# A four-layer graph network: exponents spread to partitions by DMA, a scattered first layer, a normalisation on other engines

**Trace summary.** One profiled execution on the slowest core, in us unless ns is written; L12 is line 12 of the kernel. 1 busy time (PEld: TensorE's weight loads), 2 busy tenths in 40 slices (PEclk: granted clock), 3 DMA queues, 4 the chain that ended last, 5 costly groups with the idle time before them and its releaser, 6 DMA issues. The chain is left out here.

```text
span 6965.5 us, 88840 instructions
## 1 busy us (share of the span) xinstructions
PE 4888.6 (70%) x19614; PEld 2964.4 (43%) x19614; DVE 5122.3 (74%) x11199; ACT 2772.7 (40%) x6048; POOL 4346.3 (62%) x4068
## 2 busy tenths in 40 slices
PE   7899829999988878656755775777777689990000
PEld 2444414444447767545653222333333576760000
DVE  8777756666656664695477998676666569998999
ACT  0688702222235553101203776455555323332333
POOL 0566613434347767676676776566665667777776
PEclk9999959999999989768977888988888799995555
DMA  0222212222236667676676887222221576765665
GB/s 3 38 40 40 36 56 75 81 75 81 75 110 227 227 202 226 188 199 192 203 228 222 305 304 270 63 70 70 70 70 60 167 212 226 228 217 214 237 229 202
DMA packets 590944, 1051.97 MB, mean 151 GB/s; under 512 B 173742, under 2 KB 424401, under 8 KB 590852
## 3 DMA queue, kind: packets, MB, share of 16 engines
q10 hardware_dynamic: 202512, 410.18, 16.0%
q1 hardware_dynamic: 225420, 327.63, 15.8%
q0 software_dynamic: 162928, 313.25, 15.7%
HBM read 710.13 MB, written 438.84 MB: 165 GB/s over the span
## 5 line engine op out<-in xcount | busy, mean ns | idle before, releaser
L1554 POOL DMA_INDIRECT node_g<-sums,node_idx x1173 | 1283.2, 1094 | 453.2 <-issue 351.3
L818 POOL DMA_INDIRECT hyp_rows<-sums,hyp_meta x588 | 620.3, 1055 | 249.4 <-issue 165.6
L879 DVE TENSOR_TENSOR_SCAN hyp_acc<-hyp_keep,hyp_acc,hyp_turn 128x512 f32<-128x512 bf16 x392 | 480.3, 1267 | 381.7 <-PE hyp_turn L837 381.7
L1044 POOL DMA_INDIRECT att_src_rows<-in_x_dram,att_meta x196 | 206.5, 1054 | 526.7 <-DMA att_reset<-reset 432.3
L837 PE MATMUL hyp_turn<-ident,hyp_rows 128*128 128x128 f32 x1568 | 270.3, 328 | 375.8 <-DMA hyp_rows<-sums,hyp_meta 315.6
L930 ACT ACTIVATE hyp_res<-hyp_row,hyp_meta 128x256 f32<-128x256 f32 x392 | 164.2, 470 | 702.9 <-PE hyp_row L850 702.9
L1894 POOL DMA_INDIRECT nodes<-gat_dst_rows,gat_meta x196 | 246.0, 1255 | 300.0 <-ACT gat_dst_rows L2033 249.6
L1585 PE MATMUL node_y<-w_Ws,node_x_T 128*128 128x256 f32 x1564 | 377.9, 402 | 75.9 <-DVE node_res L1707 75.9
L837 PEld LDWEIGHTS hyp_turn<-ident,hyp_rows 128*128 128x128 f32 x1568 | 216.6, 168 | 437.6 <-DMA hyp_rows<-sums,hyp_meta 312.1
L1664 ACT ACTIVATE node_res<-node_res,node_shift,node_rstd 128x256 f32<-128x256 f32 (+1 forms) x782 | 398.1, 593 | 1.6 <-DVE node_shift L1749 1.6
L850 PE MATMUL hyp_row<-w_W,hyp_acc 128*128 128x256 f32 x1568 | 365.2, 388 | 0.0
(11 more groups left out here) (393 smaller groups left out, 14028.2 us busy)
## 6 DMA issues: line engine op xcount, KB each, us to landing
sums<-hyp_res ACTq DMA_DIRECT2D x196, 512.0 KB, 3.7
nodes<-node_res ACTq DMA_DIRECT2D x130, 768.0 KB
node_x<-nodes SPq DMA_DIRECT2D x130, 768.0 KB
node_x<-in_x_dram SPq DMA_DIRECT2D x65, 768.0 KB
nodes<-node_twice ACTq DMA_DIRECT2D x65, 768.0 KB, 4.8
rooted<-node_res ACTq DMA_DIRECT2D x65, 768.0 KB
final_x<-nodes SPq DMA_DIRECT2D x65, 768.0 KB
final_y<-rooted SPq DMA_DIRECT2D x65, 768.0 KB
```

The lines of the kernel that those rows point to most:

```text
L818: pool.indirect_dma_start(out=rows[u][:, t, :], out_offset=None, in_=table, in_offset=bass.IndirectOffsetOnAxis(ap=meta[u][:, IDX + t:IDX ...
L879: dve.tensor_tensor_scan(acc[u][:, h, :], keep[u][:], turn_ps[u % WB][:, h, :], acc[(u - 1) % SL][:, h, CH - 1:CH], ALU.mult, ALU.add).the ...
L1554: pool.indirect_dma_start(out=g_in[u][0:parts, j, :], out_offset=None, in_=sums, in_offset=bass.IndirectOffsetOnAxis(ap=idx[u][0:parts, j: ...
```

**Timings so far.**

| what | value |
|---|---|
| time, median of 3 runs | 6967.52 us (6964.39 to 6969.81) |
| the profiled execution's own time | 6967.52 us |
| its span in the trace | 6965.5 us |
| TensorE, matmuls | 4888.6 us busy (70%) |
| VectorE | 5122.3 us busy (74%) |
| ScalarE | 2772.7 us busy (40%) |
| GpSimd | 4346.3 us busy (62%) |
| mean granted TensorE clock | 0.859 of full speed |
| DMA | 1051.97 MB, mean 151 GB/s |

**Task.**

```python
def L0(x, edge_index, Wq, bq, Wk, bk, Wv, bv, Ws, bs):          # 8 heads of 32
    q, k, v = x @ Wq + bq, x @ Wk + bk, x @ Wv + bv             # (n, H, C)
    alpha = einsum('ehc,ehc->eh', q[dst], k[src]) / sqrt(C)
    ex = exp(alpha - segment_max(alpha, dst)[dst])
    attn = ex / segment_sum(ex, dst)[dst]
    return segment_sum(v[src] * attn[:, :, None], dst) + x @ Ws + bs

def L2(x, edge_index, W, att):                                  # 4 heads of 64
    Wh = (x @ W.T).reshape(n, H, C)
    e = leaky_relu(e_src[src] + e_dst[dst], 0.2)                # two small products with att
    ex = exp(e - segment_max(e, dst)[dst])
    return elu(segment_sum(ex / segment_sum(ex, dst)[dst] * Wh[src], dst))

def L3(x, edge_weight, W_rel, b_rel, W_root, gamma, beta, ...):
    out = segment_sum(x[src] * edge_weight, dst) @ W_rel.T + b_rel + x @ W_root.T
    out = relu((out - out.mean(0)) * rsqrt(out.var(0) + EPS) * gamma + beta)
    return relu(out + x)

x = layernorm(x + L0(x));  x = layernorm(x + L1(x))
x = layernorm(x + L2(x));  x = layernorm(x + L3(x))
```

**Patch.** Both attentions: the matmuls that spread the exponents are gone. After the exponentials SyncE issues two DMAs per chunk, from the heads' 8 (or 4) SBUF partitions to all 128, 512 KB each (128 x 1024 float32), into a buffer of two chunks. The scan for the maximum adds its reset after the maximum, and both differences come from one gap by two minima with zero. The order on every engine is looser: the steps of one iteration belong to chunks up to nine apart. In the second attention, and on SyncE in the first, the loop over the chunks is written out in full.

First layer: the attention, now `dot_pass`, scatters its finished rows to the nodes, in a table `delta`. ScalarE's DMA queue fills that table with the bias while the sort counts, and node0 loads it with plain DMAs in place of the indirect ones. The separate addition of the bias `bs` is gone (it is joined to the value's bias).

Final pass: the rows are turned by TensorE so that the batch norm's coefficients stand per partition; ScalarE applies scale, shift and relu in one operation; TensorE turns the result back, and VectorE adds the residual from PSUM. GpSimd does nothing there.

```diff
+                    for j in range(G):
+                        act.dma_start(fill_rows[:, j, :], fill_with.partition_broadcast(P)).then_inc(s_fill_in, 16)
+                    act.wait_ge(s_fill_in, 16 * G)
+
+                    def fill(g, u, turn, parts, tiles):
+                        act.dma_start(node_rows(filled_table, g, parts, tiles), fill_rows[0:parts, 0:tiles, :]
+                                      ).then_inc(s_filled, 16)
+                    groups(act, 1, fill)
...
+                    sp.wait_ge(s_filled, 16 * (NG + 1))
...
+                def scatter(c, u, turn):
+                    pool.wait_ge(put_in[u].sem, put_in[u].at(turn))
+                    pool.wait_ge(divided.sem, divided.at(c))
+                    pool.sem_inc(beat, 1)
+                    for t in range(TPC):
+                        pool.indirect_dma_start(
+                            out=out, out_offset=bass.IndirectOffsetOnAxis(ap=put[u][:, t:t + 1], axis=0),
+                            in_=res[u][:, t, :], in_offset=None, bounds_check=last, oob_is_err=False
+                        ).then_inc(sent[u].sem, 16)
...
+                def load(c, u, turn):
                     sp.wait_ge(turned.sem, turned.at(c - SL))
                     sp.wait_ge(maxed.sem, maxed.at(c - SL))
                     sp.dma_start(meta[u][:], k.meta["dst"][:, bass.ds(c, 1), :].rearrange("p a w -> p (a w)")
                                  ).then_inc(loaded[u].sem, 16)
                     sp.dma_start(reset[u][:], k.reset[bass.ds(c * CH, CH)].partition_broadcast(heads)
                                  ).then_inc(loaded[u].sem, 16)
-                rounds(sp, NCH, SL, chunk)
+
+                def load_put(c, u, turn):
+                    if later(turn):
+                        sp.wait_ge(sent[u].sem, sent[u].at(turn - 1))
+                    sp.dma_start(put[u][:], k.meta["dst"][:, bass.ds(c, 1), PUT:PUT + TPC].rearrange("p a w -> p (a w)")
+                                 ).then_inc(put_in[u].sem, 16)
+
+                def spread_heads(c, u, turn):
+                    sp.wait_ge(exped.sem, exped.at(c))
+                    sp.wait_ge(ran.sem, ran.at(c - NEAR))
+                    for h in range(H):
+                        sp.dma_start(
+                            spread[u % NEAR][:, h, :, :].rearrange("p s c -> p (s c)"),
+                            expo[u % NEAR][h * HPP:(h + 1) * HPP].rearrange("n s c -> n (s c)").unsqueeze(1)
+                            .to_broadcast([HPP, CPH, 2 * CH])).then_inc(spread_in[u].sem, 16)
+
+                written_out(SL, (0, load), (-5, spread_heads), (-6, load_put))
...
-                def spread_half(c, u, h):
-                    at = slice(h * P, (h + 1) * P)
-                    if h == 0:
-                        pe.wait_ge(exped.sem, exped.at(c))
-                        pe.wait_ge(divided.sem, divided.at(c - 1))
-                    else:
-                        pe.wait_ge(parted.sem, parted.at(c, h))
-                        pe.wait_ge(ran.sem, ran.at(c, h))
-                    pe.matmul(back_ps[0][:], sel_T[:, at], expo[u][:, 1, :], start=True, stop=True)
-                    pe.matmul(back_ps[1][:], sel_T[:, at], expo[u][:, 0, :], start=True, stop=True).then_inc(spread.sem, 1)
...
+                chunks(pe, SL, (0, turn_src), (-1, scores), (0, turn_dst), (-1, partial(values, half=0)),
+                       (-1, partial(values, half=1)), (-3, partial(turn_back, n=0)), (0, partial(ask, half=0)),
+                       (0, partial(key, half=0)), (0, partial(ask, half=1)), (0, partial(key, half=1)),
+                       (-3, partial(turn_back, n=1)), (-2, turn_denominators))
...
                 def exponents(c, u, turn):
-                    before = (u - 1) % SL
+                    now, before = u % NEAR, (u - 1) % NEAR
                     dve.wait_ge(scored.sem, scored.at(c))
...
                     dve.wait_ge(loaded[u].sem, loaded[u].at(turn))
                     dve.wait_ge(maxed.sem, maxed.at(c - 1))
-                    dve.tensor_copy(top_m[u][:, 0:1], top_m[before][:, CH:CH + 1])
-                    dve.tensor_tensor_scan(top_m[u][:, 1:CH + 1], reset[u][:], scores, top_m[before][:, CH:CH + 1],
-                                           ALU.add, ALU.max).then_inc(maxed.sem, 1)
-                    dve.wait_ge(maxed.sem, maxed.at(c, 1))
-                    dve.tensor_tensor(shifted[:], top_m[u][:, 0:CH], reset[u][:], ALU.add).then_inc(maxed.sem, 1)
-                    dve.wait_ge(exped.sem, exped.at(c - SL))
-                    dve.tensor_tensor(diff[u][:, 1, :], scores, top_m[u][:, 1:CH + 1], ALU.subtract).then_inc(diffed.sem, 1)
+                    dve.tensor_copy(top_m[now][:, 0:1], top_m[before][:, CH:CH + 1])
+                    dve.tensor_tensor_scan(top_m[now][:, 1:CH + 1], score_ps[0:heads, :], reset[u][:],
+                                           top_m[before][:, CH:CH + 1], ALU.max, ALU.add).then_inc(maxed.sem, 1)
                     dve.wait_ge(maxed.sem, maxed.at(c))
-                    dve.tensor_tensor(diff[u][:, 0, :], shifted[:], top_m[u][:, 1:CH + 1], ALU.subtract
-                                      ).then_inc(diffed.sem, 1)
...
+                    dve.wait_ge(diffed.sem, diffed.at(c - 1))
+                    dve.tensor_tensor(gap[:], score_ps[0:heads, :], top_m[now][:, 0:CH], ALU.subtract).then_inc(gapped.sem, 1)
+                    dve.wait_ge(gapped.sem, gapped.at(c))
+                    dve.wait_ge(exped.sem, exped.at(c - NEAR))
+                    dve.tensor_scalar(diff[now][:, 1, :], gap[:], 0.0, None, ALU.min).then_inc(diffed.sem, 1)
+                    dve.tensor_scalar(diff[now][:, 0, :], gap[:], -1.0, 0.0, ALU.mult, ALU.min).then_inc(diffed.sem, 1)
...
+                chunks(dve, SL, (-4, partial(divide, n=1)), (-1, exponents), (-3, invert), (-2, denominators),
+                       (-2, partial(numerators, h=0)), (-2, partial(numerators, h=1)), (-3, partial(divide, n=0)),
+                       (0, partial(multiply, half=0)), (0, partial(multiply, half=1)))
...
+def written_out(unroll, *step):
+
+    for g in range(NCH - min(offset for offset, _ in step)):
+        for offset, work in step:
+            if 0 <= g + offset < NCH:
+                work(g + offset, (g + offset) % unroll, (g + offset) // unroll)
...
+                    if dense is None:
+                        sp.dma_start(idx[u][0:parts, 0:tiles],
+                                     ends[bass.ds(g * (P * G), parts * tiles)].rearrange("(p j) -> p j", j=tiles)
+                                     ).then_inc(loaded[u].sem, 16)
+                    else:
+                        sp.dma_start(g_in[u][0:parts, 0:tiles, :], node_rows(dense, g, parts, tiles)
+                                     ).then_inc(loaded[u].sem, 16)
...
+                    sp.wait_ge(maxed.sem, maxed.at(c - FAR))
+                    sp.dma_start(reset[u % FAR][:], k.reset[bass.ds(c * CH, CH)].partition_broadcast(heads)
                                  ).then_inc(loaded[u].sem, 16)
-                chunks(sp, SL, (0, load))
+
...
+                written_out(SL, (0, load), (-5, spread_heads))
...
-                chunks(pe, SL, (1, turn_src), (0, partial(spread_half, h=0)), (1, turn_dst), (0, turn_denominators),
-                       (0, partial(spread_half, h=1)), (1, front_scores), (0, turn_back), (1, project))
+                written_out(SL, (0, turn_src), (-1, partial(project, half=0)), (0, turn_dst), (-1, partial(project, half=1)),
+                            (-3, turn_back), (-2, turn_denominators), (0, front_scores))
...
-                chunks(dve, SL, (0, denominators), (0, partial(numerators, h=0)), (0, invert), (0, partial(numerators, h=1)),
-                       (1, exponents), (-3, reciprocals), (0, divide), (-3, shifts), (-1, raise_rows), (-1, lower_rows),
-                       (-1, statistics), (-1, aggregate))
+                written_out(SL, (-1, exponents), (-2, denominators), (-3, invert), (-2, partial(numerators, h=0)),
+                            (-2, partial(numerators, h=1)), (-3, divide), (-4, raise_rows), (-4, lower_rows),
+                            (-4, statistics), (-4, aggregate), (-5, reciprocals), (-5, shifts))
...
-                def scale(g, u, turn, parts, tiles):
-                    at = (slice(0, parts), slice(0, tiles))
-                    pool.wait_ge(loaded[u].sem, loaded[u].at(turn))
-                    pool.tensor_tensor(y[u][at], y[u][at], coefs[0:parts, 0, :].unsqueeze(1).to_broadcast([parts, tiles, C]),
-                                       ALU.mult).then_inc(scaled.sem, 1)
-
-                def shift_rows(g, u, turn, parts, tiles):
-                    at = (slice(0, parts), slice(0, tiles))
-                    pool.wait_ge(scaled.sem, scaled.at(g))
-                    pool.tensor_tensor(y[u][at], y[u][at], coefs[0:parts, 1, :].unsqueeze(1).to_broadcast([parts, tiles, C]),
```

(154 more changed lines are left out.)

555 lines of the change are left out of this document (201 added, 354 removed).

**Forecast.** GpSimd's DMAs plus VectorE's waits were to bound the attentions, TensorE node0, VectorE the final pass. The sum 6967 - 150 - 130 - 75 - 160 + 60 = 6512 us was stated as 6530, range 6370 to 6710.

**Effect.** Slower: a run takes 43.5% more time than it did.

The kernel after the change takes 9993.61 us (median of 4 runs, 9988.84 to 10001.84) against 6966.35 us before (4 runs, 6964.39 to 6969.81): 1.4346 times the time, 95% interval 1.4321 to 1.4371. It is slower by 3027 us.

What follows compares the result with a forecast made beforehand.

Steps and rivals of the forecast that it cites:

- Where the work would be limited: Both attentions: GpSimd's indirect DMAs limit; 17.5 and 18.3 us per chunk expected, saving 150 and 130 us.
- The price of the spread: Spreading DMA in the attentions: 1 MB per chunk takes some 6 us with its start; VectorE waits some 3 us.
- The rival: Attentions: reads from four or eight partitions make a spread take 20 us, about 7,680 us in all; slower 0.05.
- The order: Attentions: SyncE issues the spread behind a load awaiting the next chunk's maximum, leaving VectorE about 3 us of other work.
- The pass over the nodes: Node0: without 8.2 us of indirect DMAs per group, TensorE holds it at about 7 us; 75 us less.
- The final pass: Last stage: VectorE's group falls from 10.2 to about 7.8 us with GpSimd quiet; 160 us less.
- The fill of 51 MB and the deeper pipelines: Table fill during the counting, and filling of the deeper pipelines: cost about 60 us.

**Why the prediction was wrong.**

The main cause of the slowdown is the spreading DMA. In a chunk of the first attention it takes 43.4 us from issue to use (44.2 in the second), because all its 1.05 MB are read from SBUF partitions 0 to 7 (0 to 3 in the second attention), out of which it moved 25 GB/s while it ran alone (27 in the second). VectorE stands still for 39 us per chunk. With that DMA left out, and a constant in place of its result, the kernel took 6294.20 us, so the spread costs 3699 us: more than all that the change saved.

- Where the work would be limited. The prediction took TensorE out of the lead in the first attention, by four matmuls per chunk, and put GpSimd's 12 indirect DMAs in its place, at 16 us in one attention and 17 in the other. It expected 17.5 and 18.3 us per chunk with the wait. With the spread left out the chunks took 16.4 and 17.0 us, and GpSimd issued without a pause. This step held, though in the first attention TensorE was nearly as full: 564 of 600 us busy.
- The price of the spread. This is the step that failed: "about 4.5 us at the 231 GB/s" that the pass over the nodes had moved, "some 6 us with its start". It measured 43.4 us, and VectorE waited 39 us per chunk where the prediction had 3. The 231 GB/s were read from transfers with all 128 partitions on the SBUF side. The spread writes 128 partitions, but reads eight, each 32 or 64 times over. While it ran alone it moved 25 GB/s (1.05 MB / 25 GB/s = 42 us), and 27 in the second attention.
- Source partitions or DMA engines. With one DMA per head, and source rows as they were, 0.94 of 16 engines were busy in place of 0.23 and still moved 29 GB/s, and the kernel took 9618.79 us. With the rows of exponents first copied to partitions 18 apart, and the large DMAs as they were, the spread fell to 20.4 and 26.9 us and the kernel to 8134.22 us. With the rows side by side the rate was nearly the same whether a DMA read one row (29 GB/s), two (27) or four (25): the limit is shared by neighbouring partitions, and is not the single partition's own.
- The Trainium skill, "SBUF — State Buffer", section "Door 1: The DMA port swizzle", says that groups of four neighbouring partitions share a DMA port (with another four, 32 further on) and gives 27.6 GB/s measured for partitions 0 to 3. The trace agrees, with 27 GB/s in the second attention, whose reads are all from partitions 0 to 3, and with the gain from rows 18 partitions apart, which by that section's formula are on ports of their own. In the first attention each of the two DMAs reads one such group of four, 0 to 3 or 4 to 7, and 25 GB/s with 0.23 of 16 engines fits one of them at a time. The same skill, "DMA: Bandwidth & Descriptors", section "Why a DMA increments its semaphore by 16 and not by 1", says that the slowest dimensions of source and destination decide how many engines carry a DMA. The shares of 0.23 and 0.12 of 16 agree with four and two. These few engines did not set the 43 us: with sixteen the spread still took 37.5.
- The rival. It was named: reads of four or eight partitions so slow that a spread takes 20 us, for 7,680 us in all. The mechanism was right; its size was 43 us, and the chance of a slower kernel was put at 0.05. With 43.4 us in place of 20 in all 98 chunks the rival's sum gives 7,680 + 98 x 23.4 = 9,973 us, against the 9993.61 measured, so the size of this one term is nearly the whole miss. That the sum comes so near is partly luck: its periods would be 52 and 54 us where 54.0 and 54.8 were measured, and other stages saved more than forecast. The rate was taken from the busiest row at hand, without a look at how many partitions the source had.
- The order. The prediction saw that SyncE issues the spread only behind the next chunk's maximum, so that little other work hides it. The timeline shows just that (scan at 2061.59, issue at 2063.74), and also that the exponents had been ready for 46 us, since 2017.36. An earlier issue was not tried; by the timeline it could win at most 12.7 of that chunk's 56 us.
- The pass over the nodes was forecast to lose 75 us, from 8.2 us per group of GpSimd's DMAs to 7 us of TensorE's work, and lost 108. The limit was named rightly, with TensorE busy 100 of 100 us. By the stage's length a group took 8.5 us before (554.4/65) and 6.9 after (446.0/65), so both ends were a little off, the start by more.
- The final pass was forecast to lose 160 us, from 10.2 to 7.8 us per group, and lost 209; it took 7.4 per group (477.9/65). The large addition fell from 3336 to 1758 ns and the 128x6 shift from 1776 to 154 ns with GpSimd quiet, which is what the forecast rested on. Within the kernel before, the same addition took 4.86 us beside GpSimd's work and 1.76 us where it began while GpSimd stood idle.
- The fill of 51 MB and the deeper pipelines were put at 60 us. The attention started 2.5 us later than before (1004.9 against 1002.4), so the fill was nearly free, and the pipelines' filling is inside the attentions' lengths of 866.3 and 906.5 us, which are 172 and 195 us below those before, against 150 and 130 forecast. All these small terms together made the kernel without any spread 671 us faster than the kernel before, where the prediction's sum had 455 with the spread in it.

Left open: what sixteen engines and separate source partitions do together, what an earlier issue of the spread brings, whether a source in HBM would be better, and how much of the gain comes from the looser order alone.

**What to carry to other kernels.**

Price a DMA by both of its sides, and look first at the one with the fewest partitions. A broadcast out of a handful of SBUF rows reads every byte of the result from those rows; here that ran at 25 to 29 GB/s, whether two, four or sixteen DMA engines pulled. The matmuls, at some 4.3 us per chunk ((109.8 + 100.9)/49), were the cheap way to spread the exponents, although they sat on the busiest engine. Before a large change goes in as a whole, time its one new kind of transfer by itself: the pass over the nodes and the final pass alone saved 317 us here, and that transfer cost 3699.

**What the runs showed that was not expected.**

- A high busy share of the DMA engines need not mean that they move much: 0.94 of 16 engines with 29 GB/s in the kernel with one DMA per head, 0.99 with 336 GB/s in the final pass of the kernel after. The busy share has to be read beside the GB/s.
- Slow transfers were seen to hold up the issuing engine: with one DMA per head SyncE took 26.8 us to issue eight DMAs of 128 KB, where two of 512 KB had taken 1.15 us. GpSimd's gathers of target rows beside them landed 13.2 us after their issue, against 4.0 in the kernel after (medians of eight).
- TensorE's granted clock fell with the waiting. It was 0.50 (1.2 GHz) over 2100 to 2106 us, after TensorE's last matmul had ended at 2073, against 1.00 in the first attention before. Transposes of 128x128 that took a median of 273 ns before took 421 ns in the first attention after. The low clock follows from the wait for the spread. It costs a little in turn: between the arrival of a spread and the issue of the next VectorE waits some 4 us for TensorE's scores (4.09 us before 2061.52), and over 2051 to 2062 us the mean granted clock was 0.60.
